# Attention over clicked news: 8 KB runs with 8 rows a partition, and the factor work moved from GpSimd to VectorE

**Profile.** One profiled execution on the slowest core, in us unless ns is written; L12 is line 12 of the kernel. 1 busy time (PEld: TensorE's weight loads), 2 busy tenths in 40 slices (PEclk: granted clock), 3 DMA queues, 4 the chain that ended last, 5 costly groups with the idle time before them and its releaser, 6 DMA issues. The chain is left out here.

```text
span 44.8 us, 793 instructions; the slowest of 8 cores (43.5 to 44.8 us)
## 1 busy us (share of the span) xinstructions
PE 27.6 (62%) x196; PEld 22.6 (50%) x196; DVE 29.0 (65%) x153; ACT 23.5 (52%) x84; POOL 20.8 (46%) x51
## 2 busy tenths in 40 slices
PE   0999002999999999599619939079998540000000
PEld 0997002787999993499119823077993510000000
DVE  2000006999969969999789999599999939200000
ACT  0480000030887437627299779989979988500000
POOL 4830000009999089078977597594396420000000
PEclk9999999999999999999999999965589999965555
DMA  0058998999999989999999999989997979999710
GB/s 0 0 121 261 264 219 290 322 296 344 300 311 336 337 318 278 263 311 362 388 333 384 358 322 315 369 256 384 413 424 326 417 285 391 388 355 351 296 59 4
DMA packets 3798, 13.16 MB, mean 294 GB/s; under 512 B 594, under 2 KB 594, under 8 KB 3794
## 3 DMA queue, kind: packets, MB, share of 16 engines
q1 hardware_dynamic: 3600, 13.11, 86.5%
q10 hardware_dynamic: 194, 0.01, 0.3%
HBM read 8.92 MB, written 4.19 MB: 293 GB/s over the span
## 5 line engine op out<-in xcount | busy, mean ns | idle before, releaser
L299 POOL TENSOR_TENSOR pool_product<-clicked,v_h 128x256 f32<-128x256 f32 x12 | 8.9, 764 | 9.4 <-ACT v_h L651 7.5
L680 ACT ACTIVATE out<-wide_ps,scale 128x256 f32<-128x256 f32 x24 | 9.8, 470 | 0.5 <-DVE scale L470 0.4
L557 PE MATMUL wide_ps<-ones 128*128 128x128 f32 x54 | 8.3, 323 | 1.2 <-POOL ones L278 1.2
L399 DVE CUSTOM_DVE_ANT_0 cand<-cand,v_c_ps 128x256 f32<-128x256 f32 x23 | 8.9, 400 | 0.0
L557 PEld LDWEIGHTS wide_ps<-ones 128*128 128x128 f32 x54 | 7.8, 233 | 1.2 <-POOL ones L278 1.2
L390 DVE CUSTOM_DVE_ANT_0 product<-clicked,v_h_ps 128x256 bf16<-128x256 f32 x20 | 7.7, 407 | 0.5 <-ACT keep L658 0.4
L613 PE MATMUL wide_ps<-user,spread_to 128*128 128x256 f32 x16 | 5.5, 472 | 3.9 <-ACT user L668 3.9
L305 POOL TENSOR_TENSOR cand<-cand,v_c 128x256 f32<-128x256 f32 x9 | 6.4, 734 | 1.4 <-DMA cand<-in_cand_dram 1.4
L613 PEld LDWEIGHTS wide_ps<-user,spread_to 128*128 128x128 f32 x16 | 3.2, 222 | 6.2 <-ACT user L668 5.8
L641 ACT ACTIVATE product<-pool_product 128x256 bf16<-128x256 f32 x12 | 5.0, 417 | 1.7 <-POOL pool_product L299 1.7
L619 PEld LDWEIGHTS user_ps<-ones 128*128 128x128 f32 x36 | 5.4, 224 | 0.3
(11 more groups left out here) (58 smaller groups left out, 37.7 us busy)
## 6 DMA issues: line engine op xcount, KB each, us to landing
clicked<-in_clicked_dram SPq DMA_DIRECT2D x8, 512.0 KB, 12.3
cand<-in_cand_dram SPq DMA_DIRECT2D x8, 512.0 KB, 17.5
out_dram<-out SPq DMA_DIRECT2D x8, 512.0 KB, 5.0
w_sb<-in_w_dram SPq DMA_DIRECT2D x1, 512.0 KB, 6.1
vectors_sb<-in_vectors_dram ACTq DMA_DIRECT2D x1, 2.0 KB, 6.3
masks_u<-in_masks_dram ACTq DMA_DIRECT2D x1, 8.0 KB, 6.6
bias_terms<-in_b_dram ACTq DMA_DIRECT2D x1, 0.0 KB
```

Of the source, the lines that this page charges most:

```text
L299: nc.gpsimd.tensor_tensor(pool_product[k][:, n, :], clicked_sb[k][:, i, :], v_h[:], ALU.mult).then_inc(h_multiplied, 1)
L399: last = nc.vector.tensor_tensor_reduce(out=cand_sb[k][:, i, :], in0=cand_sb[k][:, i, :], in1=v_c_ps, scale=1.0, scalar=0.0, op0=ALU.mult, ...
L557: nc.tensor.matmul(wide_ps[0][:, 0:P], ones[:, 0:P], ones[:, 0:P], start=True, stop=True)
L680: nc.scalar.activation(out_sb[k][:, i, :], wide_of(k, i // ROWS), ACT.Copy, scale=scale[k][:, i:i + 1]).then_inc(users_taken, 1)
```

**Starting point.**

| | before |
|---|---|
| time, median of 3 runs | 45.96 us (45.76 to 46.28) |
| time of the profiled execution | 46.56 us |
| span of its slowest core | 44.8 us |
| spans of the 8 cores | 43.5 to 44.8 us |
| VectorE busy | 29.0 us (65%) |
| TensorE busy | 27.6 us (62%) |
| ScalarE busy | 23.5 us (52%) |
| GpSimd busy | 20.8 us (46%) |
| DMA | 13.16 MB, 3798 packets, mean 294 GB/s |

**Computes.**

```
v_c = W1[:, :d].T @ w2
v_h = W1[:, d:].T @ w2
bias = dot(w2, b1) + b2[0]
scores = (cand @ v_c)[:, :, None] + (clicked @ v_h)[:, None, :] + bias
scores = where(mask_hist[:, None, :], scores, finfo.min)
weights = softmax(scores, axis=-1)
weights = where(mask_cand[:, :, None], weights, 0.0)
user_vector = einsum('bch,bhd->bcd', weights, clicked)
```

**Modification.** A chunk is now 16 batches with 8 neighbouring rows on a partition, so a DMA moves a whole chunk of a tensor (1 MiB) in runs of 8 KB, for loads and stores alike. The loads go clicked 0, candidates 0, clicked 1, candidates 1, clicked 2, clicked 3, candidates 2, candidates 3. GpSimd keeps only its products (three rows of every transfer but the last); factors and scales of all chunks are VectorE's. Scores are formed negated, so the subtraction of the top goes into ScalarE's exponential, and one spread matmul serves all rows of chunks 0 and 1 (in chunks 2 and 3 it is done twice, into two banks). The second mask is cast and turned after the first. The core of the diff:

```
-GROUPS = 2
-BATCHES = 8
+HALVES = 2
+BATCHES = 16
-POOLED_CAND = ((0, 1, 4), (0, 4), (0, 4), (0, 4))
+POOLED_CAND = ((0, 1, 4), (0, 1, 4), (0, 1, 4), (0, 4))
+WIDE_BANK = ((0, 0), (1, 1), (2, 3), (0, 1))
...
-    rows_of = "(k g b) (j r) d -> k (b j) g r d"
+    rows_of = "(k b) (j r) d -> k (b j) r d"
...
             def load_clicked(k):
-                for g in range(GROUPS):
-                    half = slice(g * ROWS, (g + 1) * ROWS)
-                    sp.dma_start(clicked_sb[k][:, half, :], clicked_v[k][:, g]).then_inc(clicked_in[k][g], 16)
+                sp.dma_start(clicked_sb[k][:], clicked_v[k]).then_inc(clicked_in[k], 16)
...
-            load_clicked(0)
-            for k in range(1, CHUNKS):
+            for k in range(LAST - 1):
                 load_clicked(k)
-                load_cand(k - 1)
+                load_cand(k)
+            load_clicked(LAST - 1)
+            load_clicked(LAST)
+            load_cand(LAST - 1)
             load_cand(LAST)
             for k in range(CHUNKS):
-                for g in range(GROUPS):
-                    half = slice(g * ROWS, (g + 1) * ROWS)
-                    rows_taken, rows = taken(k, g)
+                for h in range(HALVES):
+                    rows_taken, rows = taken(k, h)
                     sp.wait_ge(rows_taken, rows)
-                    sp.dma_start(out_v[k][:, g], out_sb[k][:, half, :]).then_inc(stored, 16)
-            sp.wait_ge(stored, 16 * CHUNKS * GROUPS)
+                sp.dma_start(out_v[k], out_sb[k][:]).then_inc(stored, 16)
+            sp.wait_ge(stored, 16 * CHUNKS)
...
             pool.wait_ge(v_h_ready, 1)
-            clicked_products(0, 0, 3)
-            clicked_products(1, 0, 3)
+            clicked_products(0)
             pool.wait_ge(v_c_ready, 1)
             cand_products(0)
-            for k in range(2, CHUNKS):
-                clicked_products(k, 0, 2)
-                factors(k - 2)
-                clicked_products(k, 2, 3)
-                row_scale(k - 2)
-                cand_products(k - 1)
-            factors(LAST - 1)
-            cand_products(LAST)
-            factors(LAST)
+            clicked_products(1)
+            cand_products(1)
+            clicked_products(2)
+            clicked_products(3)
+            cand_products(2)
+            cand_products(3)
...
-            def below_top(k):
...
+            def back_from_top(k):
+                dve.wait_ge(c_dots, k + 1)
+                dve.wait_ge(c_summed, count(POOLED_CAND, k + 1))
+                dve.wait_ge(top_kept, k + 1)
+                nc.vector.scalar_tensor_tensor(out=c_back[k][:], in0=s_c[k][:], scalar=top_wide[k][:, 0:1], in1=s_c[k][:],
+                                               op0=ALU.subtract, op1=ALU.subtract).then_inc(c_returned, 1)
+            def hold(k):
+                dve.wait_ge(c_returned, k + 1)
+                nc.vector.tensor_scalar(c_held[k][:], c_back[k][:], top_wide[k][:, 0:1], SLACK, ALU.add,
+                                        ALU.min).then_inc(c_ready, 1)
...
             clicked_dots(0, 0, None)
+            cast_mask(1)
...
-            dots_and_tops(clicked_dots, 1, 0)
             dve.wait_ge(v_c_ready, 1)
...
+            dots_and_tops(cand_dots, 0, 0)
+            clicked_dots_and_factors(1, 0)
+            find_scale(0)
+            dots_and_tops(cand_dots, 1, 1)
+            clicked_dots_and_factors(2, 1)
+            find_scale(1)
+            dots_and_tops(clicked_dots, 3, 2)
+            cand_dots(2, 0, 1)
+            mask_scores(3)
+            place_weights(2)
...
+            cand_dots(3, 5, None)
+            find_scale(2)
+            add_sums(3)
+            back_from_top(3)
+            hold(3)
+            take_half(2, 0)
+            times_sum(3)
+            keep_factor(3)
+            invert(3)
+            find_scale(3)
+            take_half(3, 0)
```

More of the change, by code:

```diff
@@ L50, in candidate_attention_kernel @@
     KT = HID // P
-    CHUNKS = B // (GROUPS * BATCHES)
-    MASK_ROWS = B // 2
+    CHUNKS = B // BATCHES
     SLOTS = CHUNKS * PAIRS
-    SMALL = GROUPS * BATCHES
     STRIP = 32
     STRIPS = P // STRIP
-    WIDE_BANKS = 4
-    assert H == C == SPAN * ROWS and D == 256 and MASK_ROWS == 4 * CHUNKS * GROUPS
+    MASK_ROWS = B // 2
+    MASK_PARTS = MASK_ROWS // CHUNKS
+    assert H == C == SPAN * PAIRS and D == 256 and B == CHUNKS * BATCHES
     assert CHUNKS == len(POOLED_CLICKED) == len(POOLED_CAND)
@@ L66, in count @@
         return sum(len(rows) for rows in pooled[:k])
-    rows_of = "(k g b) (j r) d -> k (b j) g r d"
-    clicked_v = clicked.rearrange(rows_of, g=GROUPS, b=BATCHES, r=ROWS)
-    cand_v = cand.rearrange(rows_of, g=GROUPS, b=BATCHES, r=ROWS)
-    out_v = out.rearrange(rows_of, g=GROUPS, b=BATCHES, r=ROWS)
+    rows_of = "(k b) (j r) d -> k (b j) r d"
+    clicked_v = clicked.rearrange(rows_of, b=BATCHES, r=PAIRS)
+    cand_v = cand.rearrange(rows_of, b=BATCHES, r=PAIRS)
+    out_v = out.rearrange(rows_of, b=BATCHES, r=PAIRS)
     w1_v = w1.rearrange("(p t) n -> p t n", t=KT)
@@ L114, in candidate_attention_kernel @@
         masks_u8 = sb("masks_u8", [MASK_ROWS, 2 * P], U8)
[L115 to L116 removed]
+        masks_q = sb("masks_q", [MASK_ROWS, 2, MASK_PARTS, P], BF16)
+        floor = sb("floor", [P, SLOTS])
         keep = sb("keep", [P, SLOTS])
@@ L148, in candidate_attention_kernel, with wide_of, half_of @@
         user_ps = ps("user_ps")
[L149 to L158, removed]
+        wide_ps = [ps(f"wide_ps{n}") for n in range(4)]
+        def wide_of(k, h):
+            return wide_ps[WIDE_BANK[k][h]][:, 0:D]
+        def half_of(h):
+            return slice(h * ROWS, (h + 1) * ROWS)
         bias_ps = wide_ps[2][:, 0:KT + 1]
[L161 to L165, removed]
+        masks_ps = [wide_ps[3][:, m * SLOTS:(m + 1) * SLOTS] for m in range(2)]
+        clicked_in = [sem(f"clicked_in{k}") for k in range(CHUNKS)]
+        cand_in = [sem(f"cand_in{k}") for k in range(CHUNKS)]
         w1_in = sem("w1_in")
@@ L193, in candidate_attention_kernel @@
         bias_ready = sem("bias_ready")
+        mask_parts_ready = sem("mask_parts_ready")
         masks_cast = sem("masks_cast")
         masks_turned = sem("masks_turned")
-        masks_ready = sem("masks_ready")
+        floor_ready = sem("floor_ready")
+        keep_ready = sem("keep_ready")
         h_multiplied = sem("h_multiplied")
@@ L233, in candidate_attention_kernel, with taken, spread @@
         LAST = CHUNKS - 1
[L235 to L240, removed]
+        def taken(k, h):
+            by_vector = (k, h) in VECTOR_TAKES
+            before = [(a, b) for a in range(CHUNKS) for b in range(HALVES)
+                      if (a, b) <= (k, h) and ((a, b) in VECTOR_TAKES) == by_vector]
             return (vector_taken, len(before)) if by_vector else (users_taken, ROWS * len(before))
[L243 to L247, removed]
+        def spread(k, h):
+            return sum(len(set(banks)) for banks in WIDE_BANK[:k]) + (h + 1 if len(set(WIDE_BANK[k])) > 1 else 1)
         @block.sync
@@ L293, in _, with clicked_products @@
                                     base=SPAN - 1, channel_multiplier=-1).then_inc(same_batch_ready, 1)
[L295 to L298, removed]
+            def clicked_products(k):
+                pool.wait_ge(clicked_in[k], 16)
+                for n, i in enumerate(POOLED_CLICKED[k]):
                     nc.gpsimd.tensor_tensor(pool_product[k][:, n, :], clicked_sb[k][:, i, :], v_h[:],
@@ L350, in _ @@
             nc.vector.memset(bias_terms[:], 0.0).then_inc(bias_zeroed, 1)
-            nc.vector.memset(slot_of[:], 0.0).then_inc(slots_zeroed, 1)
-            for k in range(CHUNKS):
-                nc.vector.memset(row_top[k][:], 0.0).then_inc(tops_zeroed, 1)
             dve.wait_ge(vectors_in, 16)
@@ L358, in _ @@
             dve.wait_ge(ident_ready, 1)
-            quarters = ident[0:MASK_ROWS, 0:MASK_ROWS].rearrange("q (g b) -> q g b", b=4)
-            nc.vector.tensor_reduce(out=mask_quarter[:], in_=quarters.rearrange("q g b -> q b g"), axis=AX.X,
+            parts = ident[0:MASK_ROWS, 0:MASK_ROWS].rearrange("q (k e) -> q k e", k=CHUNKS)
+            nc.vector.tensor_reduce(out=mask_part[:], in_=parts.rearrange("q k e -> q e k"), axis=AX.X,
                                     op=ALU.max).then_inc(mask_parts_ready, 1)
-            nc.vector.tensor_reduce(out=mask_group[:], in_=quarters, axis=AX.X, op=ALU.max).then_inc(mask_parts_ready, 1)
-            dve.wait_ge(batch_of_ready, 1)
-            dve.wait_ge(slots_zeroed, 1)
-            for g in range(GROUPS):
-                nc.vector.tensor_copy(slot_of[:, g, g * BATCHES:(g + 1) * BATCHES], batch_of[:]).then_inc(slot_of_ready, 1)
+            nc.vector.tensor_reduce(out=mask_chunk[:], in_=parts, axis=AX.X, op=ALU.max).then_inc(mask_parts_ready, 1)
             for k in range(CHUNKS):
@@ L373, in _, with cast_mask @@
             dve.wait_ge(user_of_ready, 1)
```

(187 more changed lines are left out.)

172 lines of the change are left out of this document (48 added, 124 removed).

**Predicted.** The prediction took DMA transfers to set the pace where the change acts. From 45.96 us, terms of -0.9, +0.6 and -0.3 us (together -0.6) gave 45.4 us, with a range of 43.6 to 47.0 us.

**Outcome.** The edit cost 12.6% of the run time.

| | before | after |
|---|---|---|
| time, median | 46.28 us (45.76 to 48.28, 5 runs) | 51.63 us (51.41 to 52.08, 5 runs) |
| ratio | 1 | 1.1257 (95% interval 1.113 to 1.1385) |
| span of the slowest core | 44.8 us | 49.9 us |
| spans of the 8 cores | 43.5 to 44.8 us | 46.0 to 49.9 us |
| busy: VectorE, TensorE, ScalarE, GpSimd | 29.0, 27.6, 23.5, 20.8 us | 30.1, 32.6, 23.4, 18.2 us |

The kernel is 12.6% slower.

What follows compares the result with a forecast made beforehand.

Steps and rivals of the forecast that it cites:

- the longer runs: Queue 1's packets: 8 KB runs halve them, saving at most 1.9 us, or nothing if bytes alone count; estimate -0.9 us.
- the work after the last load: Tail: VectorE takes some three short operations net per chunk from GpSimd, last candidates arrive whole; +0.6 us.
- the stores: Last store waits for both halves, but chunk 1's is ready earlier, so less queues in the final 5.2 us wait; -0.3 us.
- all loads stand ahead of all stores in one queue, so the order of loads shifts work but removes no bytes: Queue of loads and stores: load order was taken to leave the bytes unchanged; no term in us was given for it.
- the transfers set the pace: From 12 to 40 us: DMA share 0.93 to 1.02 was taken as the limit where the change acts.
- the factor work on VectorE: After the last load: some three short operations net per chunk at 0.17 to 0.2 us, within the +0.6 us term.
- The way to the other side: 8 KB runs gain nothing, VectorE idles for whole loads, DMA before the last two stores: about 47.0 us; slower by over 1%: 0.30.

**Why the prediction was wrong.**

The forecast was 45.4 us, from 45.96 us by three terms: -0.9 us for the longer runs, +0.6 us for the work after the last load, -0.3 us for the stores. Measured were 51.63 us, ratio 1.1257.

**The main cause of the slowdown is the load order, with the order of work that follows it on the engines.** The old kernel loads clicked k+1 ahead of candidates k, the new one the other way round for the first chunks. Clicked rows feed the long chain (dot products, top, exponentials, weights, sums, spread), candidates a short one. So the exponentials of chunks 1 and 2 started at 23.91 and 31.24 us instead of 19.38 and 26.08, TensorE got its work late, and the chains of the last two chunks fell behind the last load (31.54 us), one after the other, with DMA empty for some 8.6 us. With the old order of loads and of all engines put back, and nothing else altered but the place of one small mask copy, the exponentials of chunk 2 came at 26.3 to 27.1 us on the eight cores instead of 29.3 to 31.2, the time fell from 51.63 to 48.88 us, and the ratio from 1.1257 to 1.0604 (1.0532 to 1.0676): about half of the loss. Putting back the order of the last two chunks alone gave 1.0901 (1.0835 to 1.0967). Leaving the loads in the new order, but letting ScalarE and VectorE write chunk 2's rows before they wait for chunk 3's sums, gave 1.088 (1.0773 to 1.0987): part of the loss is the order of work at the end. How much of the rest is the loads' order and how much the engines' is not shown, as no run put back only one of the two.

**The step that failed** was "all loads stand ahead of all stores in one queue, so the order of loads shifts work but removes no bytes", and with it "the transfers set the pace". DMA stayed full up to 32 us; after it the engines set the pace, and the order decides how much work is left by then. The premise was thin already in the kernel before. VectorE was busy 3.97 of 4 us there from 24 to 28 us, with the DMA share at 0.98 (window, its length, busy us of TensorE, of its weight loads, of VectorE, ScalarE and GpSimd, granted clock, DMA share, GB/s):

```profile
24.00:28.00 4.00, 3.24 (x33) 2.25 (x31) 3.97 (x26) 3.43 (x13) 3.21 (x8) 1.00 0.98 335
```

The term for the work after the last load, +0.6 us, was the one that was mis-sized: that stretch grew from about 6 to 12.8 us, and the last output row moved by +5.55 us (38.74 to 44.29). It was priced by VectorE's extra short operations, and not by following ScalarE's and TensorE's chains. The count of these operations was off too: for factors, divisors, scales and the subtraction of the top VectorE got eight more short operations in all (24 instead of 16), so two per chunk on the mean and not three, and only one more in each of the last two chunks. The forecast also called VectorE the busiest engine from 12 to 16 us (3.49 of 4 us), where its own row has TensorE at 4.00, most of it filler matmuls.

**The second cause, the factor work on VectorE,** was in the forecast, but its size depends on the order. With the old order put back, moving that work back to GpSimd took the ratio from 1.0604 (1.0532 to 1.0676) to 1.0171 (1.0033 to 1.0309), about a third of the loss (48.88 and 47.78 us). In the new order the same move gave 51.57 us, no gain, while VectorE's waits for ScalarE and TensorE grew from 5.9 to 7.3 us on one core. The forecast of 0.17 to 0.2 us for each operation was too low while GpSimd multiplies: one took 0.70 us then and 0.22 us when GpSimd was idle. The Trainium skill, "SBUF — State Buffer", section "SBUF: two separate sides", says that VectorE and GpSimd share a port pair that one instruction holds alone to its end; on VectorE's side this concerns instructions with two SBUF inputs, against a GpSimd instruction that reads SBUF, or in a two-port mode. This case's trace agrees (0.70 and 0.22 us; the operation has two such inputs, and GpSimd's multiply reads SBUF).

**TensorE's clock** was not in the forecast. On the slowest core TensorE had idled 1.99 us before 24.27 us and 1.22 us before 26.89 us; the granted clock was 0.73 from 24 to 28 us and 0.50, the level of 1.2 GHz, from 28 to 36 us. Sums and spread of chunk 2 took 1.93 and 2.08 us there, against 1.07 and 1.13 us at full clock for chunk 3. But the clock is not what the order costs: with the old order put back the spread of chunk 2 took 2.07 or 2.08 us on all eight cores, after the change on seven of eight, and still the ratio fell from 1.1257 to 1.0604. In the kernel before it took 1.9 us or more on three of eight cores, so the clock may hold a part of what was left; no run changed the clock alone. Leaving out the filler matmuls after chunk 2 did not help (51.3 us): the sums behind them then ran at the lower clock on six of eight cores.

**The longer runs** gave about what was estimated: the queue's packets took 37.1 to 37.7 us of 16 engines on the eight cores instead of 38.0 to 38.8, some 0.8 us less, against an estimate of 0.9. It bought nothing, as the transfers no longer set the end; and with the old order put back the packets took 37.5 to 38.2 us, so not all of it need come from the runs. **The stores** were forecast at -0.3 us; on the slowest cores the final wait went from 5.2 to 4.8 us, but on all eight cores it was 4.6 to 5.3 us against 3.6 to 5.2 before, so that term did not come. **The way to the other side** that the forecast named had DMA idle before the last two stores, and that is what happened; but it was laid to whole transfers and to gaps of VectorE in front of them, and priced at 47.0 us. Whole transfers were not the main loss: splitting them into halves gave 1.099 (1.0884 to 1.1096) in the new order, a fifth of the loss, and with the old order and the factor work put back 50.85 us against 47.78 whole.

**What stays open:** with old order and factor work put back 1.7% (0.3 to 3.1%) is left, in the layout, the spread, the third pooled row, the whole stores or the mask; no run told these apart.

**What to carry to other kernels.**

When two inputs feed chains of different length, load the one with the long chain first, one step ahead, and let the engines follow, though the bytes and the queue stay the same: a full DMA queue hides a bad order until the last load. Price the time after the last load by following each engine's chain to the last store, over all engines, not by the one that is busiest on average. An engine's saved or added operations have no price of their own: the same move of factor work was worth 0.043 in the ratio in one order and nothing that shows in the other. Compare waits and queue times over all cores: the slowest core alone made the final wait look 0.4 us shorter here, where it was not.

**What the runs showed of the hardware.**

Runs of 4 KB are not all alike. In the kernel before, where a 512 KB transfer is one stretch of memory, queue 1's packets took 38.0 to 38.8 us of 16 engines on the eight cores for 13.11 MB. With the same size and number of packets (3,600), but each 4 KB taken out of every 8 KB, they took 39.2 to 42.0 us with halves in the new order, 39.3 to 43.8 us with halves in the old order, and 40.1 to 42.5 us with the factor work put back as well; whole 8 KB runs took 37.1 to 37.7 us after the change and 37.4 to 38.5 us in the old order with the factor work put back. Why the halves are dear no run shows.

A short operation of VectorE with two inputs in SBUF stretched from 0.22 to 0.70 us while GpSimd multiplied 128x256 tiles (0.73 us each).
